# A graph network on one core: the search for repeated edges in the projection stages, the radial network in the updates

**Profile.** The page is one execution under the profiler, slowest core; times in us unless marked ns, Lnnn a source line. Parts: engine busy times, 40 slices in busy tenths (PEclk is TensorE's granted clock), DMA queues, the critical chain, the costliest instruction groups (busy, mean ns, idle before and its releaser), DMA issues. The chain is left out here.

```text
span 4073.4 us, 41463 instructions
## 1 busy us (share of the span) xinstructions
PE 2673.4 (66%) x11504; PEld 1717.5 (42%) x11504; DVE 1838.6 (45%) x4301; ACT 1080.3 (27%) x2841; POOL 2160.4 (53%) x1937
## 2 busy tenths in 40 slices
PE   0125887466664358854666633778978888859697
PEld 0113554455553235533555522354444444434344
DVE  4113666456554525544665535011028878830203
ACT  0002333122222423321222225510024555510001
POOL 3025888777773248887777735740027777720000
PEclk9996555688776565556888765957959999969796
DMA  9956999789983469987998843715626666567371
GB/s 376 336 156 236 365 368 355 217 261 264 266 255 112 76 217 380 370 290 202 265 266 267 256 118 74 189 47 187 218 67 187 187 183 189 157 158 273 126 267 44
DMA packets 723325, 898.71 MB, mean 221 GB/s; under 512 B 137941, under 2 KB 608159, under 8 KB 682539
## 3 DMA queue, kind: packets, MB, share of 16 engines
q1 hardware_dynamic: 367004, 552.75, 40.2%
q0 software_dynamic: 118784, 157.05, 16.6%
q10 hardware_dynamic: 237344, 186.68, 14.0%
HBM read 466.85 MB, written 429.48 MB: 220 GB/s over the span
## 5 line engine op out<-in xcount | busy, mean ns | idle before, releaser
L1699 POOL DMA_INDIRECT att_rows<-table,kvrow x784 | 799.3, 1019 | 252.2 <-issue 234.3
L1419 POOL DMA_INDIRECT matrix<-count,place x392 | 611.9, 1561 | 156.7 <-issue 116.5
L2099 POOL DMA_INDIRECT msg_rows<-rows,msg_src x392 | 408.8, 1043 | 352.5 <-DMA msg_src<-in_src_pt 233.3
L1591 PE MATMUL tab_bank<-wk,tab_kv 32*128 32x256 f32 x1600 | 406.2, 693 | 103.3 <-DVE tab_part L1521 98.4
L1521 DVE COPY tab_part<-tab_bank 128x512 f32<-128x512 f32 x400 | 266.0, 686 | 315.8 <-DMA table<-tab_part 205.2
L1754 PE MATMUL att_po<-att_message,att_mate 128*128 128x264 f32 (+1 forms) x1568 | 390.0, 403 | 10.7 <-ACT att_out L1822 5.5
L1591 PE MATMUL tab_bank<-wv,tab_kv 32*128 32x256 f32 x1600 | 362.0, 626 | 0.0
L1723 PE MATMUL att_pq<-a,att_mate 128*128 128x128 f32 x1152 | 211.6, 342 | 221.7 <-DVE att_prod L1880 221.3
L1575 ACT ACTIVATE tab_part<-tab_bank 128x512 f32<-128x512 f32 x400 | 221.7, 594 | 414.3 <-DMA table<-tab_part 362.9
L1754 PEld LDWEIGHTS att_po<-att_message,att_mate 128*128 128x128 f32 x1568 | 302.6, 235 | 63.4 <-DVE att_message L1931 22.3
L1880 DVE TENSOR_TENSOR att_prod<-att_rows,att_pq 128x512 f32<-128x512 f32 x196 | 134.5, 686 | 426.6 <-DMA att_rows<-table,kvrow 426.6
(11 more groups left out here) (394 smaller groups left out, 4177.5 us busy)
## 6 DMA issues: line engine op xcount, KB each, us to landing
table<-tab_part SPq DMA_DIRECT2D x200, 1024.0 KB
gsum_cells<-matrix SPq DMA_DIRECT2D x50, 1604.0 KB
att_sums<-att_out ACTq DMA_DIRECT2D x196, 272.0 KB
matrix<-a ACTq DMA_DIRECT2D x25, 1604.0 KB
nb_cells<-matrix SPq DMA_DIRECT2D x25, 1604.0 KB
a<-query_rows SPq DMA_DIRECT2D x144, 256.0 KB
query_rows<-a ACTq DMA_DIRECT2D x16, 1568.0 KB
tab_keys<-cells SPq DMA_DIRECT2D x98, 256.0 KB
```

Of the source, the lines that this page charges most:

```text
L1419: nc.gpsimd.indirect_dma_start(D.matrix, bass.IndirectOffsetOnAxis(ap=K.place[:, col:col + 1], axis=0), K.count[:, col:col + 1], None, com ...
L1591: last = nc.tensor.matmul(bank[q % 2 * 4 + quad][:, k * (W // 2):(k + 1) * (W // 2)], kv[u][rows, k, :], w[rows, q * 8:q * 8 + 8, :].rearr ...
L1699: nc.gpsimd.indirect_dma_start(rows[g % RR][:, j, :], None, D.table, bass.IndirectOffsetOnAxis(ap=K.kvrow[:, t:t + 1], axis=0)).then_inc(r ...
L2099: nc.gpsimd.indirect_dma_start(rows[g % RR][:, j, :], None, D.rows, bass.IndirectOffsetOnAxis(ap=src[:, t:t + 1], axis=0)).then_inc(rows_i ...
```

**Starting point.**

| | before |
|---|---|
| median of 3 runs | 4072.41 us (4063.58 to 4074.68) |
| the profiled execution's own time | 4075.08 us |
| its span in the profile | 4073.4 us |
| mean granted TensorE clock | 0.756 |
| busy, share of the span: PE, DVE, ACT, POOL | 66%, 45%, 27%, 53% |

**Reference program.**

```python
edge_index = jnp.stack([src, dst])
x = _layernorm(x + _L0_gnn_ref(x, node_type_16, edge_type_32, src, dst, ...))   # graph transformer, two layers
x = _layernorm(x + _L1_gnn_ref(x, edge_index, edge_attr_128, ...))              # sums over neighbours
x = _layernorm(x + _L2_gnn_ref(x, edge_attr_4, edge_attr_8, ...))               # messages, weighted by a radial network
x = _layernorm(x + _L3_gnn_ref(x, edge_index, ...))                             # two graph convolutions

def gt_layer(x, ntype, etype, src, dst, Wk, Wq, Wv, Wa, Watt, Wmsg, pri, skip, g, b):   # in L0
    k = typed_linear(x, ntype, Wk); q = typed_linear(x, ntype, Wq); v = typed_linear(x, ntype, Wv)
    kT = jnp.einsum('nhd,htdo->nhto', k, Watt)      # for all 32 edge types
    vT = jnp.einsum('nhd,htdo->nhto', v, Wmsg)
    a = jnp.einsum('ehd,ehd->eh', kT[src, :, etype], q[dst]) * pri[:, etype].T / SQRT_D
    msg = (vT[src, :, etype] * edge_softmax(a, dst, n)[:, :, None]).reshape(-1, H * HS)
    h = jax.nn.silu(typed_linear(jax.ops.segment_sum(msg, dst, num_segments=n), ntype, Wa))
    h = h * alpha + x * (1.0 - alpha)
    return layer_norm(h) * g + b

h = jax.nn.silu(edge_feats @ A1 + b1)               # in L2: the radial network
h = jax.nn.silu(h @ A2 + b2)
tpw = h @ A3
```

**Change tried.** The search for repeated edges moves from the tables into the projections, 24 turns in the first and 25 in the second; the projections gather and transpose their rows themselves (`collect` goes), ACT empties their PSUM banks instead of DVE, and their small weights are loaded by GpSimd. Their large weights are loaded in the stage before (slot index, first update). The radial stage goes: its network is computed in the two updates (24 and 25 pairs of tiles), its 7 turns of additions behind the gathers of the two attentions (3 and 4), and its load of `same` in `first_rows`. `first_rows` and `next_rows` no longer add biases and the degree by matmuls of one row: DVE adds them, partly in the stage before; the reciprocal roots of the degrees are made in an earlier stage.

```diff
+def load_projection(nc, K, D, sp, l, w):
+    for m, weight in enumerate((D.L0_gnn_Wq, D.L0_gnn_Wk, D.L0_gnn_Wv)):
+        sp.dma_start(w[:, :, m * P:(m + 1) * P], weight[l].rearrange("t d o -> d t o")).then_inc(K.weights, 16)
...
 def project(...):
+            def load_keys(i):
+                for h in range(2):
+                    half = 2 * i + h
+                    if half >= 4:
+                        sp.wait_ge(weighed, (half - 3) * HALF)
+                    sp.dma_start(keys[half % 4][:, :, :],
+                                 cells[place_turns[i], h * HALF:(h + 1) * HALF, :].partition_broadcast(P)).then_inc(keys_in[half % 4], 16)
...
         def _(pool):
             nc.gpsimd.memset(wk[:, :, :], 0.0).then_inc(w_zeroed, 1)
             nc.gpsimd.memset(wv[:, :, :], 0.0).then_inc(w_zeroed, 1)
+            pool.wait_ge(w_zeroed, 2)
+            for h in range(HEADS):
+                f, o = slice(h * HS, (h + 1) * HS), slice(h % 2 * HS, (h % 2 + 1) * HS)
+                nc.gpsimd.dma_start(pri[f, :], D.L0_gnn_pri[l, h, :].partition_broadcast(HS)).then_inc(w_put, 16)
+                nc.gpsimd.dma_start(wk[f, :, o], D.L0_gnn_Watt[l, h, :, :, :].rearrange("t d o -> d t o")).then_inc(w_put, 16)
+                nc.gpsimd.dma_start(wv[f, :, o], D.L0_gnn_Wmsg[l, h, :, :, :].rearrange("t d o -> d t o")).then_inc(w_put, 16)
+            for u in range(2):
+                pool.wait_ge(stored[u], 16 * (n // 2))
+            for t in range(NT):
+                nc.gpsimd.indirect_dma_start(rows[:, t, :], None, D.qkv,
+                                             bass.IndirectOffsetOnAxis(ap=K.slot[:, t:t + 1], axis=0)).then_inc(fetched[t // J], 16)
...
         def _(dve):
+            for i in range(AHEAD):
+                search(i)
             dve.wait_ge(w_put, 16 * 3 * HEADS)
...
+            for i in range(AHEAD, len(place_turns)):
+                search(i)
...
 def update(...):
+            if next_w is not None:
+                load_projection(nc, K, D, sp, l + 1, next_w)
+            for i in feats:
+                sp.dma_start(feat[i - feats.start][:, :], D.ea8[i]).then_inc(feat_in, 16)
+            sp.wait_ge(zeroed, 2)
+            for i in range(2):
+                h = slice(i * 64, i * 64 + 64)
+                for j in range(STACK):
+                    sp.dma_start(a1[(2 * j + i) * 8:(2 * j + i + 1) * 8, j, h], D.L2_gnn_A1).then_inc(net_in, 16)
...
         def _(pe):
                 last.then_inc(turned, 1)
+                if k == 0:
+                    pe.wait_ge(net_in, 16 * (6 + 2 * STACK))
+                    pe.wait_ge(feat_in, 16 * len(feats))
+                for i in radial_pairs(k):
+                    first_layer(i)
+                    if i >= 1:
+                        second_layer(i - 1)
...
         def _(act):
                     nc.scalar.activation(turn[u][:, :], flip[u][:, :], ACT.Copy).then_inc(copied, 1)
+                    if k == 0:
+                        act.wait_ge(net_in, 16 * (6 + 2 * STACK))
+                    for i in radial_pairs(k):
+                        first_layer(i)
+                        if i >= 1:
+                            second_layer(i - 1)
                     act.wait_ge(mapped, k + 1)
...
 def next_rows(...):
                 for j in range(m):
-                    nc.tensor.matmul(acc[u][:, j * P:(j + 1) * P], K.all_ones[0:1, :], bias_row[:, :], start=True, stop=False)
                     last = nc.tensor.matmul(acc[u][:, j * P:(j + 1) * P], cols[:, (k * J + j) * P:(k * J + j + 1) * P],
-                                            first_weight[:, :], start=False, stop=True)
+                                            first_weight[:, :], start=True, stop=True)
...
 def adjacency(...):
+            if residual is not None:
+                dve.wait_ge(bias_in, 16)
+                nc.vector.tensor_tensor(residual[:, :, :], residual[:, :, :], next_bias[:, :].unsqueeze(1).broadcast_to([P, NT, P]),
+                                        ALU.add).then_inc(biased, 1)
...
-def count_turns(nc, K, D, pool, turns, added, placed=None, place_turns=()):
+def count_turns(nc, K, D, pool, turns, added):
     for i, turn in enumerate(turns):
-        if turn in place_turns:
-            pool.wait_ge(placed, place_turns.index(turn) + 1)
...
 def attention(...):
+            count_turns(nc, K, D, pool, turns, turned_in)
             pool.wait_ge(tails_in[0], 16 * J)
...
 def build(...):
-                    project(nc, K, D, l, hx, wk, wv)
...
-                    collect(nc, K, f"col{l}", D.qkv, 3 * P, rows, [key, value])
-                    relation_table(nc, K, D, f"tab{l}", wk, wv, key, value, rows, range(21) if l == 0 else range(21, 42),
-                                   range(32) if l == 0 else range(32, TURNS))
-                attention(nc, K, D, f"att{l}", l, a)
-                update(nc, K, D, l, hx, store=l == LAYERS - 1)
...
+                project(nc, K, D, l, hx, w, wk, wv, rows, (key, value), range(FIRST) if l == 0 else range(FIRST, TURNS))
+                relation_table(nc, K, D, f"tab{l}", wk, wv, key, value, rows, range(21) if l == 0 else range(24, 45))
+                table.close()
+                attention(nc, K, D, f"att{l}", l, a, range(21, 24) if l == 0 else range(45, TURNS))
...
+                update(nc, K, D, l, hx, l == LAYERS - 1, w)
...
-        radial(nc, K, D, "rad", range(42, TURNS))
```

More of the change, by code:

```diff
@@ L23 @@
 TURNS = TILES // STREAMS
+FIRST = 24
 AW = NP + STREAMS
@@ L484, in project, with many @@
         pri = s.sb("pri", [P, RELS])
-        rows = D.qkv.rearrange("(k j p) d -> k p j d", p=P, j=J)
+        keys_in = [s.sem(f"keys_in{u}") for u in range(4)]
+        weighed, counted, placed = s.sem("weighed"), s.sem("counted"), s.sem("placed")
+        keys = [s.sb(f"keys{u}", [P, HALF, P]) for u in range(4)]
+        equal = [s.sb(f"equal{u}", [P, P]) for u in range(2)]
+        found, again, away = (s.sb(x, [P, STREAMS]) for x in ("found", "again", "away"))
+        cells = D.cells.rearrange("(k i c) -> i k c", k=STREAMS, c=P)
+        rows_d = D.qkv.rearrange("(k j p) d -> k p j d", p=P, j=J)
         block = s.block()
+        def many(k):
+            return min(NT, k * J + J) - k * J
         @block.sync
         def _(sp):
[L490 to L496, removed]
+            def load_keys(i):
[5 more added lines that the diff above has]
+                                 cells[place_turns[i], h * HALF:(h + 1) * HALF, :].partition_broadcast(P)).then_inc(keys_in[half % 4], 16)
+            for i in range(len(place_turns)):
+                load_keys(i)
         @block.gpsimd
@@ L512, in _ @@
             flip_in(1)
-            for m in range(3):
-                pe.wait_ge(loaded[m], 16)
+            pe.wait_ge(K.weights, 48 * (l + 1))
             for k in range(n):
@@ L524, in _, with turn_out @@
                     flip_in(k + 2)
+            pe.wait_ge(evac, J * n)
+            for k in range(tiles):
+                pe.wait_ge(fetched[k], 16 * many(k))
+                for m in range(2):
+                    i = k * 2 + m
+                    if i >= J:
+                        pe.wait_ge(kept, i - J + 1)
+                    for j in range(many(k)):
+                        last = nc.tensor.transpose(acc[i % J][:, j * P:(j + 1) * P], rows[:, k * J + j, (m + 1) * P:(m + 2) * P],
+                                                   K.ident[:, :])
+                    last.then_inc(flipped, 1)
         @block.scalar
         def _(act):
[L528 to L535, removed]
+            def turn_out(k):
                 act.wait_ge(turned, k + 1)
@@ L539, in _ @@
                 nc.scalar.activation(turn[k % 2][:, :], flip[k % 2][:, :], ACT.Copy).then_inc(copied, 1)
+            turn_out(0)
+            for k in range(n):
+                if k + 1 < n:
+                    turn_out(k + 1)
+                if k >= 2:
+                    act.wait_ge(stored[k % 2], 16 * (k // 2))
+                for j in range(J):
+                    act.wait_ge(mapped, J * k + j + 1)
+                    nc.scalar.activation(out[k % 2][:, j, :], acc[j][:, 0:M], ACT.Copy).then_inc(evac, 1)
+                act.wait_ge(evac, J * (k + 1))
+                act.dma_start(rows_d[k], out[k % 2][:, :, :]).then_inc(stored[k % 2], 16)
@@ L541, in _, with weigh @@
+            for k in range(tiles):
+                size = many(k) * P
+                for m in range(2):
+                    i = k * 2 + m
+                    act.wait_ge(flipped, i + 1)
+                    nc.scalar.activation(outs[m][:, k * W:k * W + size], acc[i % J][:, 0:size], ACT.Copy).then_inc(kept, 1)
         @block.vector
         def _(dve):
[L543 to L548, removed]
+            def weigh(i, k):
+                half = 2 * i + k // HALF
+                if k % HALF == 0:
+                    dve.wait_ge(keys_in[half % 4], 16 * (half // 4 + 1))
+                if k == 0 and i >= 1:
+                    dve.wait_ge(counted, 5 * i)
```

(92 more changed lines are left out.)

266 lines of the change are left out of this document (83 added, 183 removed).

**Estimate beforehand.** GpSimd's additions were to bound the tables, DVE's search the projections, and PE and ACT by turns the updates. Sum: 4072 - 123 - 45 + 16 + 8 + 10 + 100 = about 4038 us, 3985 to 4095 in 8 of 10 cases.

**Outcome.** Slower: a run takes 1.6% more time than it did.

The changed kernel takes 4138.16 us (median of 8 runs, 4129.82 to 4148.20) against 4072.55 us before (8 runs): a ratio of 1.0164, with a 95% interval of 1.0150 to 1.0178. It is slower by 66 us, where 34 us less was forecast. The profiled execution took 4146.06 us, its span is 4144.3 us.

What follows compares the result with a forecast made beforehand.

Steps and rivals of the forecast that it cites:

- The failed step: Relation tables: GpSimd's 168 additions at 1.56 us plus 0.30 us issue set 313 of 360 us, whatever else leaves.
- the tables: Both relation tables: no change expected from moving the search out, since GpSimd ends the stage and its additions stay.
- the other terms: Outside tables and biases: projections +16, slot stage +8, attentions +10, updates +100, radial stage -123 us.
- the biases: Last stage and two others: dropping the matmuls that add the bias gains about 15 us each, 45 us together.
- The projections: Both projections: DVE's search, about 4.2 us a turn, sets the end at about 111 us; 8 us added per layer.
- The weights loaded ahead: Slot stage and first update: the weights take their transfer time there, about 8 us in the slot stage.
- The radial stage and the updates: The 123 us radial stage goes; its 49 pairs add 55 us to the first update, 45 us to the second.
- The strongest way to the other side: Updates become PE-bound at the low clock, adding 143 us, with late projection weights: about 4110 us; slower kernel 0.20.
- The additions behind the attentions' gathers: Attentions: the radial stage's 56 additions at 1.86 us move where GpSimd waits for the tail; 10 us sticks out.

**Why the prediction was wrong.**

**The main cause: GpSimd's additions into the matrix wait behind the table's stores.** GpSimd adds the edges' counts into a matrix in memory by small indirect transfers, the additions, while SP stores the table of keys and values. The prediction said that taking the search for repeated edges out of the tables changes nothing there, because GpSimd ends that stage with 168 additions of 1.86 us, and their number stays. The number stayed; their price didn't. While the table is stored at 393 GB/s with nothing else in SP's queue, an addition takes 2.65 us instead of 1.87, since GpSimd, with eight in flight, waits for earlier ones to land: 186.8 us in all, against 3.1 us before. The tables went from 359 to 425 us each, 133 us together, in a kernel that became 66 us slower. The failed step is that an instruction's length and its issue were taken for its price; the price held only as long as landing was quicker than issuing. The forecast missed by 100 us: the tables cost 133 us more than said, the other terms some 42 us more, and the biases gave 72 us more than said.

**What showed it.** With the search alone put back into the tables and all else changed, the kernel took 3940 us, 198 us less, and the tables 359 us each. It isn't the search's vector work: this alone, done a second time in the tables, gave 4143 us and left the stores' rate as it was (391 GB/s). It is the loads of the keys that the search compares: these alone, with nobody reading them, gave 4016 us and tables of 358 us. They are 512-byte packets of 0.032 us between 8 KB packets of 0.322 us, and without them the engines moved the additions' packets and SP's nearly one to one (55.3 against 53.9 per us). Stores of 4 KB packets freed the additions too (4009 us). But 8 KB stores in two halves also did: wholly with halves of 64 partitions (4004 us), where the stores slowed to 326 GB/s; partly with halves of every other partition (4032 us), where they kept 384 and an addition took 1.88 us at first and 2.47 us later. The waits were for a few of the 16 parts in which an addition lands: three to eight came 13 to 20 us after the instruction, the others after 3 to 6 us. Shown is that the additions wait for landing under the stores, and that the key loads, smaller packets or divided stores end or shorten the wait. Not shown is why: with the key loads the stores were slower as well (320 GB/s), and neither turns of one packet nor turns of one transfer fit all runs.

**The projections: right in kind, the size near by luck.** It was said that the search's work on DVE, 101 us for 24 turns, would set the end of a projection, at 111 us. DVE did end the stage, which took 114.5 and 117.9 us instead of 104 and 102. But in the first DVE was busy for 76 us only, and waited 34.6 us for keys (70.4 us over both), which was not in the sum. With the search put back into the tables the stage took 84 us: the search costs 65 us there against what the two stages could be, not 16.

**The weights loaded ahead: no cost seen.** 8 us were said for the slot stage; the index and slot stages together took 2.8 us less than before.

**The radial stage and the updates: right in kind, a wash.** 118.8 us went, close to the 123 said. The updates grew by 66 and 57 us (55 and 45 said), 123 us. The first network matmul of the first update starts 31 us into the stage, at 1412.1 us, after PE had waited 15 us for the last of the small loads, which come one behind the other in one queue. SP's timeline there:

```profile
1381.52 0.74 SPq L695 DMA_DIRECT2D upd_w<-in_L_gnn_Wa  x1
...
1391.01 4.79 SPq L474 DMA_DIRECT2D w<-in_L_gnn_Wv  x1
1396.17 4.90 SPq L701 DMA_DIRECT2D upd_feat<-in_ea  x3
...
1409.76 0.60 SPq L709 DMA_DIRECT2D upd_bb<-in_L_gnn_b  x1
```

After that PE and ACT wait for each other by turns. ACT does two activations for each pair, 687 and 681 ns, as long as in the radial stage, and was busy for 75 of the stage's last 104.5 us; how much of the growth is ACT's alone wasn't tried.

**The strongest way to the other side was the wrong one.** That the updates would be bound by PE at the low clock was named as the likeliest way to a slower kernel. In the first update PE was busy for 74 of 153 us, against 31 of 87 us before, and the mean granted clock rose from 0.50, the lower level of 1.2 GHz, to 0.76, between the two levels.

**The additions behind the attentions' gathers: partly hidden.** 10 us were said. The two attentions grew by 6 and 20 us; in the second the 32 additions end at 2661.5 us and hold up GpSimd's last scatters, which follow at once.

**The biases: far too small.** Three stages were to gain 15 us each from dropping the matmuls that add the bias. The last gained 21 us, the one after the neighbour sums 27 us, `first_rows` 69 us. There two groups of one-row matmuls went, 39 us of PE at a clock of 0.50. The stretches of `first_rows` up to GpSimd's last gather and behind it, in the kernel before:

```profile
2642.90:2706.50 63.60, 38.33 (x121) 27.45 (x121) 9.54 (x39) 11.59 (x25) 47.91 (x50) 0.50 0.29 81
2706.50:2789.60 83.10, 65.30 (x210) 48.12 (x209) 13.32 (x48) 12.50 (x30) 0.03 (x1) 0.50 0.01 1
```

and in the kernel after:

```profile
2828.90:2894.20 65.30, 36.86 (x178) 31.11 (x179) 23.73 (x81) 18.82 (x42) 49.68 (x50) 0.60 0.52 179
2894.20:2906.20 12.00, 7.96 (x53) 6.56 (x52) 6.01 (x26) 5.13 (x13) 0.00 (x0) 0.91 0.02 5
```

Before, the stage went on for 83 us behind the gathers, and PE was busy for 65 of them; now PE keeps up with the gathers, and the stage ends 12 us after them. The order of the copies and of DVE's work in that stage was changed too, and the clock rose; how much each gave wasn't tried.

**What to carry to other kernels.**

Where an engine ends a stage by issuing small transfers with a limit in flight, its price is the greater of issuing and landing; before the other traffic of that stage is changed, ask what landing will be. Taking transfers out of a full queue needn't make room for others: here the big stream took it (the stores went from 38.7 to 47.9 packets per us), and the small ones suffered. If a large store runs beside small scattered transfers, try it in smaller packets or in more transfers (here 4 KB packets took 129 us off the changed kernel, halves with 8 KB packets 106 and 134 us), and move work out of a stage only after pricing what that does to the wait that ends it.

**What the runs showed of the hardware.**

Transfers that nobody reads, 98 of 256 KB, made the kernel 122 us faster, because beside them the additions no longer waited to land. Where the changed kernel's additions waited, it was for three to eight of the 16 parts of a landing, mostly 13 to 20 us after the instruction; the rest came after 3 to 6 us. The same store issued as two halves of 64 partitions ran at 326 GB/s against 393 as one, and as two halves of every other partition at 384, each beside additions at another rate. An addition into memory by GpSimd's indirect transfer took 1.56 us of its engine for 128 numbers, where a gather of 128 rows took 0.95 to 1.04 us.
